# Wide attention: probabilities transposed in half tiles by products with a diagonal of 1 / sum

## The edit

TensorE no longer transposes the probabilities with an identity after GpSimd has scaled them. GpSimd makes, for each unit, a tile of 128 partitions by 64 columns: two identities of 64, one above the other, with each row multiplied by the reciprocal of that query row's sum. TensorE takes each tile of 64 query rows by 128 keys of the unscaled exponentials as weights and multiplies it with the matching 64 rows of that tile, which transposes and scales it in one float32 product. The upper halves of both units of a pair go to one PSUM bank, the lower halves to another; ScalarE copies the upper bank for both units, VectorE the lower one. In stage 0 the second mask product covers 64 columns in place of 128.

```diff
@@ -351,6 +351,19 @@
 
 
 
+def pool_pair_attention(nc, pool, A, b, norm_row=None):
+
+    U = QT * A.heads
+    for u in range(U):
+        pool.wait_ge(A.rinv_ready, at(b, U, u + 1))
+        apart(pool, A.passed["pool"])
+        nc.gpsimd.tensor_scalar(A.diagonals[:, u % P_SLOTS, :], A.ident_stack, A.rinv[:, u:u + 1], 1.0, ALU.mult, ALU.mult).then_inc(A.probs_ready, 1)
+        if norm_row is not None and u == 5:
+            pool_rstd(nc, pool, A, norm_row)
+        if A.bias is not None and u == U // 2:
+            pool_bias(nc, pool, A, b)
+
+
 PAIR_BANKS, PAIR_LAG, PAIR_VALUES_LAG = 4, 4, 12
 
 
@@ -376,18 +389,28 @@
         if A.causal:
             rows = slice(64 * j, 64 * j + 64)
             for r in range(2):
-                last = nc.tensor.matmul(S[:, nk - P:nk], A.ident_halves[rows, r, :], A.future_halves[rows, r, :], start=False, stop=(r == 1))
+                last = nc.tensor.matmul(S[:, nk - P + 64 * r:nk], A.ident_halves[rows, r, :], A.future_halves[rows, r, 64 * r:], start=False, stop=(r == 1))
         last.then_inc(A.scores_ready, 1)
 
     def transposes(u):
+
         pe.wait_ge(A.probs_ready, at(b, U, u + 1))
         if u < 2:
             pe.wait_ge(A.y_added, at(b, QT, 0))
-        if u >= 3:
-            pe.wait_ge(A.probsT_copied[(u - 3) % 2], at(b, U // 2, (u - 3) // 2 + 1))
-        for k in range(pair_keys(A, u)):
-            last = nc.tensor.transpose(A.TB[u % 3][:, k * P:(k + 1) * P], A.probs[:, u % P_SLOTS, k * P:(k + 1) * P], A.ident)
-        last.then_inc(A.probsT_ready, 1)
+        if u % 2 == 0:
+            for c in (u - 3, u - 2):
+                if c >= 0:
+                    pe.wait_ge(A.probsT_copied[c % 2], at(b, U // 2, c // 2 + 1))
+        apart(pe, A.passed["pe"])
+        n = pair_keys(A, u)
+        for k in range(n):
+            for half in range(2):
+                rows = slice(64 * half, 64 * half + 64)
+                c0 = 64 * (n * (u % 2) + k)
+                last = nc.tensor.matmul(A.TB[(u - u % 2 + half) % 3][:, c0:c0 + 64], A.probs[rows, u % P_SLOTS, k * P:(k + 1) * P],
+                                        A.diagonals[rows, u % P_SLOTS, :], start=True, stop=True)
+                if k == n - 1:
+                    last.then_inc(A.probsT_ready[half], 1)
 
     def values(pair):
         for e in range(2):
@@ -414,13 +437,15 @@
 def pair_copy(nc, eng, A, b, u):
 
     U = QT * A.heads
-    pair, qt, j = pair_unit(u)
+    pair, qt, _ = pair_unit(u)
     n = pair_keys(A, u)
-    eng.wait_ge(A.probsT_ready, at(b, U, u + 1))
+    half = 0 if eng is nc.scalar else 1
+    eng.wait_ge(A.probsT_ready[half], at(b, U, u + 2))
     eng.wait_ge(A.values_done, at(b, A.heads // 2, pair - 1))
-    out = A.probsT[:, pair % 2, j, 0:n, qt * P:(qt + 1) * P]
-    in_ = A.TB[u % 3][:, 0:n * P].rearrange("p (k q) -> p k q", k=n)
-    if j == 0:
+    q0 = qt * P + 64 * half
+    out = A.probsT[:, pair % 2, :, 0:n, q0:q0 + 64]
+    in_ = A.TB[(u + half) % 3][:, 0:2 * n * 64].rearrange("p (j k q) -> p j k q", j=2, k=n)
+    if half == 0:
         nc.scalar.activation(out, in_, ACT.Copy).then_inc(A.probsT_copied[0], 1)
     else:
         nc.vector.tensor_copy(out, in_).then_inc(A.probsT_copied[1], 1)
@@ -432,14 +457,15 @@
     def exps(u):
         nk = pair_keys(A, u) * P
         act.wait_ge(A.negmax_ready, at(b, U, u + 1))
-        act.wait_ge(A.probsT_ready, at(b, U, u - P_SLOTS + 1))
+        for half in range(2):
+            act.wait_ge(A.probsT_ready[half], at(b, U, u - P_SLOTS + 1))
         nc.scalar.activation(A.probs[:, u % P_SLOTS, 0:nk], A.S[u % PAIR_BANKS][:, 0:nk], ACT.Exp,
                              bias=A.negmax[:, u:u + 1], accum_out=A.sums[:, u:u + 1]).then_inc(A.exp_done, 1)
 
     for i in range(U + PAIR_LAG):
         v = i - PAIR_LAG
         if v >= 0 and v % 2 == 0:
-            pair_copy(nc, act, A, b, v)
+            pair_copy(nc, nc.scalar, A, b, v)
         if i < U:
             exps(i)
 
@@ -471,7 +497,7 @@
             rinv(i - 1)
         v = i - PAIR_LAG
         if 0 <= v < U and v % 2 == 1:
-            pair_copy(nc, dve, A, b, v)
+            pair_copy(nc, nc.vector, A, b, v - 1)
         v = i - PAIR_VALUES_LAG - 2
         if v >= 0 and v % (2 * QT) == 0:
             copy_z(v // (2 * QT))
@@ -548,6 +574,7 @@
         bring(0, "l0a_wv", t, KT, 512)
         bring(0, "l0a_wo", t, 8, D)
         bring(0, "l0a_bo", t, D)
+        rest_of_even_0 = t
         t = carve(weights[1])
         bring(1, "l0x_wq", t, KT, 512)
         bring(1, "l0x_wk", t, 2, 512, rows=96)
@@ -661,14 +688,17 @@
                 L.heads, L.causal = heads, causal
                 L.scores_ready, L.negmax_ready, L.exp_done, L.rinv_ready = (
                     L.sem(s) for s in ("scores_ready", "negmax_ready", "exp_done", "rinv_ready"))
-                L.probs_ready, L.probsT_ready, L.values_done, L.z_copied = (
-                    L.sem(s) for s in ("probs_ready", "probsT_ready", "values_done", "z_copied"))
+                L.probs_ready, L.values_done, L.z_copied = (L.sem(s) for s in ("probs_ready", "values_done", "z_copied"))
+                L.probsT_ready = [L.sem("upper_probsT_ready"), L.sem("lower_probsT_ready")]
                 L.probsT_copied = [L.sem("probsT_copied_act"), L.sem("probsT_copied_dve")]
                 L.S, L.TB, L.Z = [banks[i][:] for i in range(PAIR_BANKS)], [banks[i][:] for i in range(4, 7)], banks[7][:]
                 L.J = L.TB[0:2]
                 L.probs = take(P_SLOTS, T)
                 L.probsT = take(2, 2 * QT, T).rearrange("p s (j k) q -> p s j k q", j=2)
                 L.negmax, L.sums, L.rinv = take(QT * heads), take(QT * heads), take(QT * heads)
+                take_more = take if context else rest_of_even_0
+                L.diagonals, L.ident_stack = take_more(P_SLOTS, 64), take_more(64)
+                stack_made = L.sem("stack_made")
                 halves_made = L.sem("halves_made")
                 take_part = carve(nc.alloc_sbuf_tensor(f"arena_{l}_parts", [P, 10240], FP32R))
                 high, low = {}, {}
@@ -849,13 +879,17 @@
                             apart(pool, L.passed["pool"])
                             nc.gpsimd.tensor_tensor(c_low, L.context, c_high.bitcast(F32), ALU.subtract).then_inc(cl_ready, 1)
 
+                        for half in range(2):
+                            rows = slice(64 * half, 64 * half + 64)
+                            nc.gpsimd.tensor_scalar(L.ident_stack[rows], ident[rows, rows], 1.0, 1.0, ALU.mult, ALU.mult).then_inc(stack_made, 1)
+                        pool.wait_ge(stack_made, 2)
                         if context:
                             split_context(0)
-                        pool_attention(nc, pool, L, 0, keys=pair_keys)
+                        pool_pair_attention(nc, pool, L, 0)
                         with nc.Fori(0, NB - 1, engines=[ET.Pool]) as b:
                             if context:
                                 split_context(b + 1)
-                            pool_attention(nc, pool, L, b + 1, norm_row=b, keys=pair_keys)
+                            pool_pair_attention(nc, pool, L, b + 1, norm_row=b)
                         pool_rstd(nc, pool, L, NB - 1)
 
 
```

## The program it belongs to

```python
x = layernorm(x + L0_attn(x))          # stage 0: 16 query heads of 64, 8 key/value heads, causal
x = layernorm(x + L0_xattn(x, ctx))    # stage 1: 8 heads of 64, context of 512 rows
# in both, for every head:
scores = q @ k.T / sqrt(64)            # 512 x 512; in stage 0 masked above the diagonal
probs = softmax(scores)                # exp(scores - max) / sum
z = probs @ v
out = concat(z) @ W_out + b_out
```

## The kernel as it stood

| | us |
|---|---|
| median of 3 runs (4645.71 to 4666.01) | 4651.63 |
| the profiled execution, its own time | 4639.09 |
| its span in the trace | 4637.3 |
| TensorE busy with products, whole span | 4078.8 (88%) |
| VectorE, ScalarE, GpSimd busy, whole span | 2407.1, 1780.5, 1229.8 |
| 0 to 985 us (stage 0): TensorE, VectorE, ScalarE, GpSimd busy | 886.41, 494.36, 424.84, 288.45 |
| 985 to 1690 us (stage 1): the same | 624.12, 380.87, 305.82, 236.39 |

### Profiler output for the unedited kernel

How to read it: one execution, slowest core, us unless ns; L and a number is a source line. 1 busy time by engine, 2 the same in 40 slices (tenths; PEclk the granted TensorE clock), 3 DMA queues, 4 the chain that set the end, 5 groups by cost and what they waited for, 6 DMA issues and landing times. The chain is left out here.

```text
span 4637.3 us, 73215 instructions
## 1 busy us (share of the span) xinstructions
PE 4078.8 (88%) x20812; PEld 2584.7 (56%) x20812; DVE 2407.1 (52%) x6402; ACT 1780.5 (38%) x4369; POOL 1229.8 (27%) x2211
## 2 busy tenths in 40 slices
PE   7999999989988878788778999996899999699998
PEld 5666666655554546566564555543333333577877
DVE  4445454455546556555544665653566764434343
ACT  4444444444434431111104666663355555211111
POOL 2222222233324324233224655553000000000000
PEclk9999999989999989889887998987799999899999
DMA  1000000011001010000001101101544441000000
GB/s 63 14 14 14 14 14 7 9 35 44 24 17 34 17 41 1 27 14 14 27 13 36 34 25 28 33 24 43 171 101 120 103 119 43 21 27 14 26 15 14
DMA packets 132764, 168.69 MB, mean 36 GB/s; under 512 B 20852, under 2 KB 95348, under 8 KB 131700
## 3 DMA queue, kind: packets, MB, share of 16 engines
q1 hardware_dynamic: 132600, 166.92, 12.6%
HBM read 114.91 MB, written 51.38 MB: 36 GB/s over the span
## 5 line engine op out<-in xcount | busy, mean ns | idle before, releaser
L344 POOL TENSOR_SCALAR arena<-arena 128x512 f32<-128x512 f32 (+3 forms) x800 | 464.6, 583 | 1192.2 <-DVE arena L457 1125.8
L436 ACT ACTIVATE arena<-bank,arena 128x512 f32<-128x512 f32 (+3 forms) x768 | 439.9, 578 | 298.0 <-DVE arena L453 293.8
L453 DVE TENSOR_REDUCE arena<-bank 128x1 f32<-128x512 f32 (+3 forms) x768 | 415.9, 547 | 214.4 <-PE bank L379 133.2
L1397 DVE TENSOR_REDUCE arena<-bank 128x1 f32<-128x512 f32 x512 | 339.7, 688 | 205.5 <-PE bank L1170 200.2
L389 PE MATMUL bank<-consts,arena 128*128 128x128 f32 x2304 | 367.8, 287 | 77.4 <-POOL arena L344 72.7
L227 POOL TENSOR_TENSOR small<-small,consts 128x4 f32<-128x4 f32 x48 | 48.8, 1016 | 1453.8 <-DVE small L207 1440.9
L1324 ACT ACTIVATE arena<-bank 128x512 f32<-128x512 f32 x512 | 295.8, 597 | 286.2 <-PE bank L1181 272.3
L375 PE MATMUL bank<-arena 64*128 64x512 f32 (+3 forms) x1536 | 393.2, 536 | 9.5 <-ACT arena L436 7.6
L389 PEld LDWEIGHTS bank<-consts,arena 128*128 128x128 f32 x2304 | 247.0, 142 | 225.1 <-issue 120.2
L1587 PE MATMUL bank<-experts_parts 128*128 128x512 f32 x1440 | 352.5, 395 | 15.2 <-DVE experts_parts L1709 14.4
L156 ACT ACTIVATE arena<-bank 128x512 f32<-128x512 f32 (+1 forms) x152 | 90.8, 597 | 645.3 <-PE bank L1850 250.8
(11 more groups left out here) (259 smaller groups left out, 7174.7 us busy)
## 6 DMA issues: line engine op xcount, KB each, us to landing
tokens_after<-result SPq DMA_DIRECT2D x40, 512.0 KB, 3.2
tokens<-tokens_after SPq DMA_DIRECT2D x40, 512.0 KB, 4.1
residual<-tokens_after SPq DMA_DIRECT2D x40, 512.0 KB, 3.9
l1x_q_rows<-arena_parts SPq DMA_DIRECT2D x24, 512.0 KB, 3.8
l1x_k_rows<-arena_parts SPq DMA_DIRECT2D x24, 512.0 KB, 3.8
arena_parts<-l1x_q_rows SPq DMA_DIRECT2D x64, 192.0 KB, 4.6
arena_parts<-l1x_k_rows SPq DMA_DIRECT2D x64, 192.0 KB, 5.0
weights_more<-l1a_inverse_rows SPq DMA_DIRECT2D x128, 64.0 KB, 2.0
```

The costliest lines, as they stand in the source:

```text
L344: nc.gpsimd.tensor_scalar(pr, pr, A.rinv[:, u:u + 1], 1.0, ALU.mult, ALU.mult).then_inc(A.probs_ready, 1)
L436: nc.scalar.activation(A.probs[:, u % P_SLOTS, 0:nk], A.S[u % PAIR_BANKS][:, 0:nk], ACT.Exp, bias=A.negmax[:, u:u + 1], accum_out=A.sums[: ...
L453: nc.vector.tensor_reduce(A.negmax[:, u:u + 1], A.S[u % PAIR_BANKS][:, 0:nk], AX, ALU.max, negate=True).then_inc(A.negmax_ready, 1)
L1397: nc.vector.tensor_reduce(negmax[g % 2][:, qt, column:column + 1], S[turn_of(n)], AX, ALU.max, negate=True).then_inc(max_done, 1)
```

## On the chip

Change in run time: +3.9%.

The changed kernel is slower: 4836.72 us, median of 4 runs (4821.12 to 4852.61), against 4658.82 us of the kernel before on the same chip (4 runs); the ratio is 1.039, 95% interval 1.0354 to 1.0425.

The account below looks back on a forecast made before the run. TensorE was taken to bound stages 0 and 1: 247 us more for products, against some 55 us of waits and 7 us of mask, net about 185 us slower. Predicted 4840 us, range 4670 to 5020 us.

Parts of the forecast that it names:

- the main cause: TensorE, stages 0 and 1: four float32 records per key tile, two rounds of weight loads, 0.21 us where 0.107 us stood.
- the largest term: TensorE, stages 0 and 1: the new products' weight loads over 2304 key tiles, 247 us more.
- The 0.11 us a round: TensorE: a round of two weight loads takes about 0.11 us, read from four 64-row score records in 0.32 us.
- What a shorter GpSimd step gives back: Stages 0 and 1: faster GpSimd scaling saves some 55 of the 72.7 us TensorE waited for it.
- The waits for the copies: Copies keep their sizes; one of ScalarE must precede the next pair's first transposes, about 1 us to spare, little cost.
- The shorter mask product: TensorE: half of one of two 128-column mask products saved, in 256 pairs, some 7 us.
- The other side: TensorE: weight loads hide, a key tile stays 0.107 us, only waits and mask saved, about 4590 us; faster by over 0.5%: 0.14.

## Review

### Why the prediction was right, and where its steps were not

It forecast 4840 us, 4670 to 5020 us, slower; measured were 4836.72 us, 178 us above the kernel before. The direction and the main cause held. That the total came within 4 us is luck: the largest term was put too high, two smaller ones were mis-sized and two were missing, and the errors cancelled.

**The main cause is the weight loads of float32 products.** The forecast was that each key tile of 128 keys goes from one transpose to four records, in two rounds set by weight loads, 0.21 us for 0.107 us. The trace has 0.222 us for each further key tile. With weights of 64 keys in place of 128, and as many instructions and columns, a key tile took 0.115 us and the kernel 4669.41 us, 29 us above the kernel before beside it (4640.33 us): 149 of the 178 us were gone, a part of them by the granted clock, which was 0.98 again. With 32 columns in place of 64 the 32 records of two full units took 1.78 us for 1.81: columns don't set it. With the half tiles transposed in transpose mode, one record each, the kernel took 4668.49 us, 28 us above, at a clock no higher than the changed kernel's (0.94 in both stages).

**The size of that term was put too high.** The forecast was 247 us more. The slope alone would make it 2304 x (0.222 - 0.107) = 265 us. But a run of half-tile products loses less at its ends than a run of transposes, and the scores behind it start earlier: from scores to scores, two full units took 2.08 us before and 2.75 us after, 0.67 us for eight key tiles, 0.084 us each. For 2304 of them that is about 193 us, an estimate that takes all runs to be like those of stage 1. With whole tiles by float32 products it was 3.04 us, 0.12 us a key tile.

**The 0.11 us a round did not come from the rows named for it.** The forecast read it from four 64-row score records; these took 0.32 us for two rounds, ends included, which is 0.16 us a round. 0.107 us is what one of twelve transposes took. That a round of float32 products takes 0.111 us was shown only by the runs.

The Trainium skill, "TensorE: Matmul & The Clock Gate", section "LDWEIGHTS (loading the stationary operand)", says that a load's time goes by the columns loaded and not by the rows, columns / 1.2 in ns, which makes 107 ns for 128 and 53 ns for 64. The loads of float32 products agree: 0.111 us a round with 128 columns and 0.058 us with 64, each load of 64 rows. The loads in transpose mode don't: there a round of two loads of 64 rows and 128 columns took 0.068 us (0.27 us for four), below the 107 ns, and the measurement decides. Why they are faster stays open. The same page says under Part 3, "The mechanism", that TensorE pulls a load ahead of products still running if it goes to other rows or to the background weight buffer. The runs agree: with whole tiles by float32 products, whose loads and products use all rows, a record took 0.111 us, and with 64-row products the 32 records took 1.78, 1.81 and 1.86 us for 32, 64 and 128 columns, so the streaming lies behind the loads.

**What a shorter GpSimd step gives back was wrong.** The forecast took 55 of the 72.7 us that TensorE waited for it. Given alone to the kernel before, a step of 64 columns left a wait of 42.2 us and saved 15 us (ratio 0.9953, 0.9918 to 0.9988). The step is one link in a chain of maximum, exponential, reciprocal and copy; when it is shorter, the next link is waited for: six transposes took 0.27 us less, and the next unit's scores started 0.27 us later behind them.

**What the longer TensorE work hides was missing.** Whole tiles by float32 products add some 265 us to TensorE's runs and keep GpSimd's long step, yet the kernel took only 4769.7 us, 111 us more. While TensorE is busy longer, the other engines catch up. Its wait for GpSimd went from 72.7 to 7.5 us without any change to GpSimd, and its waits for GpSimd and the copies together from 102.4 to 21.0 us. The scores of two units of 256 keys, which began one after the other before (358.40 and 359.06 us), ran as one run of four records: with their masks they took 0.75 us (719.09 to 719.84) in place of 1.40 (358.40 to 359.80). In the traces they are apart in 52 of 64 cycles before, in none with whole products and in 4 in the changed kernel, so about 48 x 0.65 = 31 us of its time are won back in this way. So the waits that the forecast credited to GpSimd would mostly have gone anyway. And what could be won back wasn't limited to the 72.7 us, as the forecast had it: the scores that run together come on top.

**The waits for the copies were put too low.** A pair's products now need ScalarE's copy of the pair ahead, for which the forecast saw "about 1 us to spare". TensorE waited 21.4 us for it, most at the end of a batch row. The larger wait is VectorE's: the values wait 38.6 us for its copies, where it was 15.2, and most of that is 0.69 us in a cycle of stage 0 (before the values at 893.03 and 904.32 us, for instance). TensorE's waits for GpSimd and for the copies together fell only from 102.4 to 75.5 us (72.7 + 15.2 + 14.5 before; 11.1 + 21.4 + 38.6 + 4.4 after).

**TensorE's clock was left out.** The granted clock, the mean of time at its two levels of 1.2 and 2.4 GHz, fell from 0.98 in both stages to 0.96 and 0.94. With the same loads and copies, and waits within a few us, but each product streaming 128 columns, it was 1.00 and 0.99 and the kernel took 4798.61 us, 38 us less, against a kernel before of the same time (4658.76 and 4658.82 us). So at most 38 of the 178 us are the clock, for which the forecast had no term; it is less against the kernel before, which didn't run at full clock either.

Put together as an estimate for the two stages: 193 us for the products, less 27 us of waits, less 31 us for the scores that run together, plus up to 38 us for the clock, makes 135 to 173 us. They grew by 182.7 us, so 10 us or more stay unexplained.

**The shorter mask product** (forecast 7 us) wasn't tried alone. In the timeline masks of one pair start 0.21 us before the transposes in the kernel before (355.94 to 356.15) and 0.08 us (1056.85 to 1056.93) or 0.35 us (1063.51 to 1063.86) before the products in the changed one; no gain can be read from that.

**The other side**, that the weight loads hide behind other work, a key tile costs no more than before and the kernel takes about 4590 us, did not happen. It wouldn't have given 4590 us either: where a key tile cost 0.115 us the kernel took 4669.41 us, 1.0049 of the kernel before. Transposed in transpose mode, the half tiles with the short GpSimd step and the copies for pairs took 1.006 of it: they gain nothing by themselves here.

### What to carry to other kernels

Folding a scale into a transpose turned it into a float32 product here, and with 64 or even 128 columns per tile the weight loads decided: count records and loaded weight columns, not only streamed columns, before moving work onto an engine that sets the pace. Take what a step costs from one whole period, scores to scores, and not from its slope alone: here they differed, 0.084 against 0.115 us a key tile. A wait shown for one engine isn't the gain of speeding that engine up: look at which link of the chain is next, and at how much of the wait would vanish if the waiting engine simply had more to do. Read the granted clock of the stage next to the time of every variant, and compare each variant with the kernel before that ran beside it: that kernel took 4658.82 us in one place and 4640.33 us in another.

### What the hardware did that was not expected

- Fewer streamed columns made the kernel slower. 32 columns a product: stage clocks 0.81 and 0.89, 4996.12 us. 64: 0.96 and 0.94, 4836.72 us. 128: 1.00 and 0.99, 4798.61 us. The records, their weight loads and the other engines' work were the same. In the changed kernel one such drop comes at the end of a batch row's attention, where the last runs are parted by waits for the copies, as its timeline in stage 1 shows:

```profile
1396.57 1.90 PE L410 MATMUL bank<-arena 64*128 64x64 f32 x32
1399.24 2.00 PE L410 MATMUL bank<-arena 64*128 64x64 f32 x32 [0.77 <-ACT arena L449]
1401.98 3.01 PE L410 MATMUL bank<-arena 64*128 64x64 f32 x32 [0.74 <-ACT arena L449]
1405.96 5.43 PE L422 MATMUL bank<-arena 128*64 128x512 f32 x16 [0.97 <-DVE arena L451]
```

  The third run of 32 records takes 3.01 us for 2.00, the values 5.43 us where the same values take 3.65 at 1392.02 us. The kernel before has such slow values at a row's end too (5.34 us at 1277.27). A longer drop of the changed kernel lies behind the start of a batch row's units: after a wait of 1.07 us for GpSimd before 1008.10 us, the 24 records from 1009.40 us take 1.83 us to the next scores for 1.36 elsewhere, and from 736 to 746 us, behind another row's start, the granted clock is 0.56.
- Half tiles in transpose mode in two groups of rows: eight records, four key tiles, in 0.27 us, where four whole transposes have 4 x 0.107 = 0.43 us. Each of the eight loads 128 columns of weights, as the products do, and a round of two takes 0.068 us where a round of two float32 products takes 0.111.
